# Before the counting build of a graph network on one core: histogram over the edges as loaded, transposes and tile bounds only in the general path, first normalisation beside the histogram

### Which function is being tuned?

```python
def _layernorm(x, axis=-1, eps=1e-05):
    m = jnp.mean(x, axis=axis, keepdims=True)
    v = jnp.var(x, axis=axis, keepdims=True)
    return (x - m) / jnp.sqrt(v + eps)
...
    def _L0_gnn_ref(label, src, dst):
...
        out_deg = jnp.clip(jax.ops.segment_sum(ones, src, num_segments=n), 1.0)
        in_deg = jnp.clip(jax.ops.segment_sum(ones, dst, num_segments=n), 1.0)
        h = label * (out_deg ** (-0.5))[:, None]
        agg = jax.ops.segment_sum(h[src], dst, num_segments=n)
        return agg * (in_deg ** (-0.5))[:, None]
...
    edge_index = jnp.stack([src, dst])
    h = jnp.maximum(_layernorm(x, axis=-1), 0.0)
    x = x + _L0_gnn_ref(h, src, dst)
    h = jnp.maximum(_layernorm(x, axis=-1), 0.0)
    x = x + _L1_gnn_ref(h, edge_index, ...)
    h = jnp.maximum(_layernorm(x, axis=-1), 0.0)
    x = x + _L2_gnn_ref(h, edge_index, ...)
    h = jnp.maximum(_layernorm(x, axis=-1), 0.0)
    x = x + _L3_gnn_ref(h, edge_index, edge_weight1, ...)
    return x
```

### What does the change do?

The edges are loaded in runs of 1563 consecutive edges per partition, and the histogram, the records and the order check are made from them as loaded, without transposes. Transposes, tile bounds and the constants for them are left to the general path, which reads the stored records back. ScalarE fills three of the four record fields. The mean and centring of X go ahead of the histogram on VectorE, the square and the scaled relu go to ScalarE, and the variance and its root lie behind the first 4 of the 28 histogram steps. The transposed attention weights move behind the histogram on TensorE. The product with the degree root is put ahead of the end of the phase, and ScalarE instead of VectorE clears half of the stage. X is loaded through ScalarE's DMA queue. The diff, cut to its core:

```diff
-FULL = (E // BLK) // BLK
+FULL = TILES // BLK
+RUN = -(-E // BLK)
+LAST_RUN = E - (BLK - 1) * RUN
...
+HIST_FIRST = 4
...
-        et, o = view(o, [BLK, 4, G * BLK], fp32)
-        key_t, dst_t, ea_t, srcb_t = (et[:, k, :] for k in range(4))
+        et, o = view(o, [BLK, TILES * 4], fp32)
+        dst_t, ea_t = (et.rearrange("p (t c) -> p t c", c=4)[:, :, k] for k in (1, 2))
...
+        L_xc, o = view(build_at + 32052, [BLK, NB, D], fp32)
+        L_in, o = view(build_at + 58136, [BLK, NB, D], fp32)
...
+            for flat, to, arrived in ((ap['dst'], dst_i, dst_in), (ap['src'], src_i, src_in), (ap['edge_weight1'].rearrange("e o -> (e o)"), ea_raw, ea_in)):
+                sp.dma_start(to[0:BLK - 1, 0:RUN], flat[0:(BLK - 1) * RUN].rearrange("(p e) -> p e", e=RUN)).then_inc(arrived, 16)
+                sp.dma_start(to[BLK - 1:BLK, 0:LAST_RUN], flat[(BLK - 1) * RUN:E].rearrange("(o e) -> o e", o=1)).then_inc(arrived, 16)
+                if to is dst_i:
+                    sp.dma_start(next_i[0:BLK - 2, :], flat[RUN:(BLK - 1) * RUN].rearrange("(p e) -> p e", e=RUN)[:, 0:1],
+                                 allow_slow_non_contiguous=True).then_inc(arrived, 16)
+                    sp.dma_start(next_i[BLK - 2:BLK - 1, :], flat[(BLK - 1) * RUN:(BLK - 1) * RUN + 1].rearrange("(o e) -> o e", o=1)).then_inc(arrived, 16)
...
-            sp.wait_ge(record_ready, 1)
-            rec3 = record.rearrange("p (g e) c -> p g (e c)", g=G)
-            last_tiles = TILES - FULL * BLK
-            sp.dma_start(records[0:FULL * BLK * BLK, :].rearrange("(g p e) c -> p g (e c)", p=BLK, e=BLK), rec3[:, 0:FULL, :]).then_inc(record_out, 16)
-            sp.dma_start(records[FULL * BLK * BLK:TILES * BLK, :].rearrange("(p e) c -> p (e c)", e=BLK), rec3[0:last_tiles, FULL, :]).then_inc(record_out, 16)
+            sp.wait_ge(record_ready, 2)
+            sp.dma_start(records[0:BLK * RUN, :].rearrange("(p e) c -> p (e c)", p=BLK), record[:, 0:RUN, :].rearrange("p e c -> p (e c)")).then_inc(record_out, 16)
+            sp.dma_start(records[BLK * RUN:TILES * BLK, :].rearrange("(p e) c -> p (e c)", p=BLK), record[:, RUN:TILES, :].rearrange("p e c -> p (e c)")).then_inc(record_out, 16)
...
             dve.drain()
-            dve.wait_ge(edges_in, 12 * 16)
-            dst_f = record[:, :, 1]
-            nc.vector.tensor_copy(dst_f, dst_i[:])
-            nc.vector.tensor_copy(srcf[:], src_i[:])
-            nc.vector.tensor_single_scalar(tmp_i[:], src_i[:], 7, ALU.arith_shift_right)
-            dve.drain()
-            nc.vector.tensor_copy(record[:, :, 3], tmp_i[:])
-            dve.drain()
-            nc.vector.tensor_single_scalar(tmp_i[:], src_i[:], BLK - 1, ALU.bitwise_and)
-            nc.vector.scalar_tensor_tensor(record[:, :, 0], dst_f, float(KEY), record[:, :, 3], ALU.mult, ALU.add)
-            nc.vector.tensor_copy(record[:, :, 2], ea_raw[:])
-            dve.drain()
-            nc.vector.tensor_copy(record[:, :, 3], tmp_i[:])
+            dve.drain().then_inc(consts_ready, 1)
+            nc.vector.memset(misfit[:], 0.0)
+            nc.vector.memset(sub_cnt[:], 0.0)
+            dve.wait_ge(dst_in, 64)
+            nc.vector.tensor_single_scalar(ints[:, 0, :], dst_i[:], 7, ALU.arith_shift_right)
+            nc.vector.tensor_single_scalar(ints[:, 1, :], dst_i[:], 3, ALU.arith_shift_right)
+            dve.wait_ge(src_in, 32)
+            nc.vector.tensor_single_scalar(blk_i[:], src_i[:], 7, ALU.arith_shift_right)
+            nc.vector.tensor_single_scalar(low_i[:], src_i[:], BLK - 1, ALU.bitwise_and)
+            dve.drain().then_inc(edges_cast, 1)
+            nc.vector.tensor_single_scalar(ints[:, 2, :], src_i[:], 6, ALU.arith_shift_right)
+            nc.vector.tensor_single_scalar(ints[:, 3, :], src_i[:], HS - 1, ALU.bitwise_and)
+            nc.vector.tensor_single_scalar(ints[:, 1, :], ints[:, 1, :], SUBS - 1, ALU.bitwise_and)
+            nc.vector.tensor_copy(hist_col[:, 1, :], ints[:, 0, :])
+            dve.drain()
+            nc.vector.tensor_copy(hist_col[:, 0, :], ints[:, 2, :])
+            nc.vector.tensor_copy(hist_row[:, 0, :], ints[:, 3, :])
+            nc.vector.tensor_copy(hist_row[:, 1, :], ints[:, 1, :])
+            nc.vector.scalar_tensor_tensor(record[:, :, 0], dst_i[:], float(KEY), blk_i[:], ALU.mult, ALU.add)
             dve.drain().then_inc(record_ready, 1)
-
-            dst3 = dst_f.rearrange("p (g e) -> p g e", g=G)
-            nc.vector.tensor_reduce(tile_lo[:], dst3, AX.X, ALU.min)
-            nc.vector.tensor_reduce(tile_hi[:], dst3, AX.X, ALU.max)
-            nc.vector.memset(hilo[:], 0.0)
-            dve.drain()
-
-            nc.vector.tensor_copy(next_f[:], next_i[:])
-            falls = falls_at.rearrange("p (g e) -> p g e", g=G)
-            nc.vector.tensor_tensor(falls[:, :, 0:BLK - 1], dst3[:, :, 0:BLK - 1], dst3[:, :, 1:BLK], ALU.is_gt)
-            dve.drain()
-            nc.vector.tensor_tensor(falls[:, :, BLK - 1], dst3[:, :, BLK - 1], next_f[:], ALU.is_gt)
-            nc.vector.memset(misfit[:], 0.0)
+            nc.vector.tensor_tensor(falls_at[:, 0:RUN - 1], dst_i[:, 0:RUN - 1], dst_i[:, 1:RUN], ALU.is_gt)
+            nc.vector.tensor_tensor(falls_at[:, RUN - 1:RUN], dst_i[:, RUN - 1:RUN], next_i[:], ALU.is_gt)
             dve.drain()
             nc.vector.tensor_reduce(misfit[:, 0:1], falls_at[:], AX.X, ALU.max)
-            phase_end(dve, 1)
-
-            for g in range(G):
-                nc.vector.tensor_scalar(over[:, 0, :], win_last[:], tile_lo[:, g:g + 1], None, ALU.is_ge)
-                dve.drain()
-                nc.vector.scalar_tensor_tensor(over[:, 1, :], win_first[:], tile_hi[:, g:g + 1], over[:, 0, :], ALU.is_le, ALU.mult)
-                dve.drain()
-                nc.vector.scalar_tensor_tensor(hilo[:, 0, :], over[:, 1, :], tile_up[:, g:g + 1], hilo[:, 0, :], ALU.mult, ALU.max)
-                nc.vector.scalar_tensor_tensor(hilo[:, 1, :], over[:, 1, :], tile_dn[:, g:g + 1], hilo[:, 1, :], ALU.mult, ALU.max)
-                dve.drain()
-            dve.drain().then_inc(hilo_ready, 1)
-            dve.wait_ge(hilo_turned, 1)
-            nc.vector.tensor_reduce(hl_max[:], banks(2, 2)[0:BQ, :].rearrange("p (k n) -> p k n", k=8), AX.X, ALU.max)
-            dve.drain()
...
-            dve.drain()
...
-            dve.wait_ge(group_kept, 2 * G)
-
-            nc.vector.tensor_copy(ints[:, 0, :], dst_t)
-            nc.vector.tensor_copy(ints[:, 1, :], src_t[:])
-            nc.vector.memset(sub_cnt[:], 0.0)
-            dve.drain()
-            nc.vector.tensor_single_scalar(ints[:, 2, :], ints[:, 0, :], 7, ALU.arith_shift_right)
-            nc.vector.tensor_single_scalar(ints[:, 3, :], ints[:, 1, :], 6, ALU.arith_shift_right)
-            dve.drain()
-            nc.vector.tensor_copy(hist_col[:, 1, :], ints[:, 2, :])
-            nc.vector.tensor_copy(hist_col[:, 0, :], ints[:, 3, :])
-            nc.vector.tensor_single_scalar(ints[:, 0, :], ints[:, 0, :], 3, ALU.arith_shift_right)
-            nc.vector.tensor_single_scalar(ints[:, 1, :], ints[:, 1, :], HS - 1, ALU.bitwise_and)
-            dve.drain()
-            nc.vector.tensor_single_scalar(ints[:, 0, :], ints[:, 0, :], SUBS - 1, ALU.bitwise_and)
-            nc.vector.tensor_copy(hist_row[:, 0, :], ints[:, 1, :])
-            dve.drain()
-            nc.vector.tensor_copy(hist_row[:, 1, :], ints[:, 0, :])
-            phase_end(dve, 2)
-
-
...
+            dve.wait_ge(x_in, 32)
+            nc.vector.tensor_reduce(stat[0][:], X[:], AX.X, ALU.add)
+            dve.drain()
+            nc.vector.tensor_scalar(stat[0][:], stat[0][:], 1.0 / D, None, ALU.mult)
+            dve.drain()
+            nc.vector.tensor_tensor(L_xc[:], X[:], per_node(stat[0]), ALU.subtract)
+            dve.drain().then_inc(centred_ready, 1)
+
+            def histogram(first, end):
+
+                with dve.Fori(first, end) as i:
+                    for s in range(2):
+                        dve.wait_ge(hist_used, i * 2 + s + 1)
+                        for k, (hot, of, at, n) in enumerate(((hot_col, hist_col[:, 0], 0, HA), (hot_col, hist_col[:, 1], HA, NB),
+                                                              (hot_row, hist_row[:, 0], 0, HS), (hot_row, hist_row[:, 1], HS, SUBS))):
+                            shape = [BLK, HB // 2, n, 2]
+                            last = nc.vector.tensor_tensor(hot[:, s, :, at:at + n, :], iota_p[:, 0:n, :].unsqueeze(1).broadcast_to(shape),
+                                                           of[:, bass.ds(i * 2 * HB + s * HB, HB)].rearrange("p (q t) -> p q t", t=2).unsqueeze(2).broadcast_to(shape),
+                                                           ALU.is_equal)
+                        last.then_inc(hist_ready, 1)
+
+            histogram(0, HIST_FIRST)
+            dve.wait_ge(squared_ready, 1)
+            nc.vector.tensor_reduce(stat[2][:], L_sq[:], AX.X, ALU.add)
+            dve.drain()
```

(263 more changed lines are left out.)

34 lines of the change are left out of this document (2 added, 32 removed).

### What does the profiler show before the change?

How to read it: one execution, slowest core, us unless ns; L and a number is a source line. 1 busy time by engine, 2 the same in 40 slices (tenths; PEclk the granted TensorE clock), 3 DMA queues, 4 the chain that set the end, 5 groups by cost and what they waited for, 6 DMA issues and landing times.

```text
span 4613.3 us, 65434 instructions
## 1 busy us (share of the span) xinstructions
PE 3886.2 (84%) x19205; PEld 2013.8 (44%) x19206; DVE 3468.0 (75%) x5108; ACT 2894.9 (63%) x3241; POOL 520.5 (11%) x1361
## 2 busy tenths in 40 slices
PE   1554999999993699999969999996999998899998
PEld 1453666666662233333423333332333333455555
DVE  4999888888948699998599999878999997311101
ACT  3003677777762699999769999976999998000001
POOL 1003555555520000000000000000000000000000
PEclk9997999999996899999989999998999999999998
DMA  2002434433442845454244454433445442877876
GB/s 66 0 0 74 136 125 141 153 129 127 153 163 63 143 158 168 157 176 135 91 133 159 155 167 159 148 105 126 154 147 164 152 151 70 250 239 223 244 234 191
DMA packets 632580, 660.81 MB, mean 143 GB/s; under 512 B 149704, under 2 KB 597016, under 8 KB 625082
## 3 DMA queue, kind: packets, MB, share of 16 engines
q1 hardware_dynamic: 613515, 525.67, 38.6%
q10 hardware_dynamic: 18864, 132.47, 7.0%
HBM read 520.70 MB, written 137.34 MB: 143 GB/s over the span
## 4 chain that ended last, share of the span: by engine, by line
PE 18%; issue 13%; DVEq 7%; DVE 7%; ACT 5%; ACTq 0%; DMA 0%; SPq 0%
PE psum L1852 12%; DVE sb_arena L1333 5%; ACT sb_arena L2207 4%; DVEq L1336 4%; DVEq L1296 3%; PE psum L1807 3%; DVE sb_arena L1298 2%; PE psum L1818 1%; ACT psum L2199 1%; PE psum L1898 0%; PE psum L1897 0%; DVE sb_arena L1426 0%; PE psum L1881 0%; PE psum L1879 0%; PE psum L1869 0%
## 5 line engine op out<-in xcount | busy, mean ns | idle before, releaser
L1807 PE MATMUL psum<-sb_arena 128*65 128x448 f32 x4116 | 1729.3, 542 | 187.4 <-DVE sb_arena L1333 175.2
L1333 DVE SCALAR_TENSOR_TENSOR sb_arena<-sb_arena 128x896 f32<-128x896 f32 x1029 | 1071.5, 1088 | 207.8 <-ACT sb_arena L2207 190.3
L2199 ACT ACTIVATE psum<-sb_arena,sb_sj 128x896 f32 (+1 forms) x1029 | 1041.0, 1012 | 216.9 <-PE psum L1785 95.4
L2207 ACT ACTIVATE sb_arena<-psum,sb_sj 128x896 f32<-128x896 f32 x1029 | 1020.7, 992 | 97.5 <-PE psum L1818 97.4
L1298 DVE CUSTOM_DVE_ANT_0 sb_arena<-sb_arena 128x6272 uint8<-128x6272 uint8 (+2 forms) x189 | 990.4, 5240 | 72.0 <-DMA sb_arena<-linked 31.5
L1807 PEld LDWEIGHTS psum<-sb_arena 128*65 128x65 f32 x4116 | 556.9, 138 | 879.9 <-issue 501.8
L947 DVE TENSOR_SCALAR sb_arena<-sb_arena 128x392 f16<-128x392 f16 x2352 | 652.6, 344 | 0.0
L1818 PE MATMUL psum<-sb_arena,sb_ones 128*128 128x448 bf16 x2058 | 567.4, 358 | 46.5 <-ACT sb_arena L2176 25.7
L1852 PE MATMUL psum<-sb_arena 128*128 128x448 f16 (+1 forms) x2744 | 544.8, 359 | 33.1 <-DVE sb_arena L1426 22.5
L1601 PE MATMUL psum<-sb_arena 128*128 128x392 f16 x2352 | 474.8, 338 | 76.3 <-DVE sb_arena L947 66.2
L2021 ACT ACTIVATE sb_arena<-psum 128x784 f16<-128x784 f32 x392 | 323.1, 824 | 294.7 <-PE psum L1601 290.1
(11 more groups left out here) (327 smaller groups left out, 2254.1 us busy)
## 6 DMA issues: line engine op xcount, KB each, us to landing
sb_arena<-counts SPq DMA_DIRECT2D x490, 784.0 KB, 6.5
sb_arena<-linked SPq DMA_DIRECT2D x147, 784.0 KB, 7.7
counts<-sb_arena ACTq DMA_DIRECT2D x56, 1344.0 KB, 4.9
linked<-sb_arena ACTq DMA_DIRECT2D x60, 784.0 KB, 3.4
sb_arena<-records SPq DMA_DIRECT2D x784, 6.0 KB, 1.8
counts<-sb_arena ACTq DMA_DIRECT2D x1, 5488.0 KB, 17.8
records<-sb_arena SPq DMA_DIRECT2D x1, 3072.0 KB, 9.8
counts<-sb_arena ACTq DMA_DIRECT2D x14, 112.0 KB, 1.7
```

The costliest lines, as they stand in the source:

```text
L1333: nc.vector.scalar_tensor_tensor(YE[:, r % RING, :], YE[:, r % RING, :], 1.0, counts_of(g, j), ALU.min, ALU.mult).then_inc(p_ready, 1)
L1807: last = nc.tensor.matmul(psum[0:D + 1, t, 0:HALF], HF[:, r * (D + 1):(r + 1) * (D + 1)], YE[:, r % RING, t * HALF:(t + 1) * HALF], start= ...
L2199: nc.scalar.activation(stage_of(odd, r), of.rearrange("p (t d) -> p t d", t=2), ACT.Relu, bias=sj8[:, r:r + 1], scale=1.0 - SLOPE).then_in ...
L2207: nc.scalar.activation(YE[:, r % RING, :].rearrange("p (t d) -> p t d", t=2), stage_of(odd, r), ACT.Exp, bias=sj2[:, r:r + 1]).then_inc(e_ ...
```

### What were the times without the change?

| | |
|---|---|
| time, median of 3 runs | 4611.78 us (4602.89 to 4616.52) |
| profiled execution | 4615.24 us, span 4613.3 us |
| TensorE matmul busy | 3886.2 us (84%) |
| VectorE busy | 3468.0 us (75%) |
| ScalarE busy | 2894.9 us (63%) |
| GpSimd busy | 520.5 us (11%) |
| mean granted TensorE clock | 0.954 |

### What did the forecast say?

VectorE was taken to bound the serial stretch ahead of the build's first window; 89 us to the histogram's end plus 35 us behind it made 124 us of 4611.8 us, so 4488 us, range 4470 to 4506 us.

### Did it help?

Run time went down by 1.4%.

The changed kernel takes 4547.60 us (median of 4 runs, 4546.39 to 4548.56) against 4612.82 us before, measured beside it: ratio 0.9862, 95% interval 0.9845 to 0.9879. It is 65 us faster where 125 us were forecast, and the time lies 42 us above the upper end of the range. The profiled execution took 4546.39 us.

A forecast was written before the change was run, and what follows sets the result against it.

The forecast's parts named there:

- destinations and sources, read in long runs per partition and issued early, are in at about 10 us: Ahead of the histogram: both edge loads land at about 10 us; before, VectorE started on the edges at 25.3 us.
- integer passes, key, order check and X: VectorE before the histogram: some eleven passes of about 1 us, key and check about 8 us, X about 7 us.
- The histogram was to keep its 203.5 us: VectorE's histogram: starts at about 37 us, 94 us earlier, length kept plus about 5 us for variance and root; net 89 us.
- the way in which the change could have ended slower: ScalarE's work and record transfers slow VectorE's 56 half steps from about 3.6 to 6.1 us, about 4628 us; slower: chance 0.02.
- the way of the run starts through memory: Behind the histogram: the starts' way through memory stays, and hides the degree root and its product.
- The clearing of the stage and the normalisation behind the flag: VectorE from 352.6 us to the split at 387.2 us: clearing (9.2 us) and normalising (25.3 us) leave this stretch, 34.6 us less.

### Why was the prediction wrong?

**The main cause.** The change gained only half of what was forecast because its edge loads each cover 127 partitions, and a load of 127 rows ran at the rate of one of the 16 DMA engines. VectorE waits for two of them, the destinations and the sources: 26 GB/s and a DMA share of 0.06 to 0.07 from 10 to 72 us, one row under way at a time, destinations in at 41.4 us, sources at 71.6 us. The third, the edge weights, cost nothing: ScalarE got them at 102.3 us and had the square ready at 114.0 us, and VectorE read it at 123.3 us without a wait. With each load cut into 112 and 15 rows and nothing else changed, the share rose to all engines (236 GB/s), the sources were in at 15.5 us and the kernel took 4490.6 us instead of 4547.6 us. Cut into 122 and 5 rows it came between: 54 to 58 GB/s, sources at 40.4 us, 4511.0 us. That X's load or the gather of single words stood in the way is out: with both taken from beside the destinations, their load still ran at 25 GB/s and the kernel took 4546.8 us.

The Trainium skill, DMA: Bandwidth & Descriptors, under Why a DMA increments its semaphore by 16 and not by 1, says that a DMA issued by the hardware queues uses the largest number of engines up to 16 that divides the size of the slowest dimension (other than one) of both its sides, and names 127 partitions as a case of one. The traces agree for 127 (26 GB/s, one row at a time) and for 122, whose largest such divisor is 2 (54 GB/s, mostly two rows at a time, the 5 rows and other loads included).

**The step that failed: "destinations and sources, read in long runs per partition and issued early, are in at about 10 us".** The 10 us were an estimate with no row behind them. They need about the rate of the kernel before, where X and the edges came in at 200 GB/s from 5 to 25 us with nearly all engines: at that rate the 1.6 MB of destinations and sources take 8 us. The step took the length of the runs and the early issue for what counts, and left out the number of rows in each DMA: 128 in the main loads before, 127 after. So the histogram started at 94.2 us and not at about 37 us. That is 57 us too late, of the 60 us by which the forecast of 4488 us was missed. With the loads cut into 112 and 15 rows the histogram started at 38.2 us, and the kernel took 4490.6 us, inside the range that was given. That it comes so close is in part luck: even then the sources were in at 15.5 us and not at 10 us, and the passes behind them took 22.7 us and not 27 us.

**What held.** From the sources' arrival to the histogram the prediction put about 27 us (10 to 37 us) of integer passes, key, order check and X; it took 22.7 us (71.56 to 94.21). The histogram was to keep its 203.5 us and take in about 5 us for the variance and the root: it takes 208.9 us (94.21 to 303.08). So ScalarE's square and 49 scaled relus beside it, and the transfer of the records, do not slow VectorE's steps; that was the way in which the change could have ended slower, and it did not occur. Behind the histogram, the way of the run starts through memory was to stay: 17.5 us before (335.05 to 352.59), 15.6 us after (303.08 to 318.67). The clearing of the stage and the normalisation behind the flag were to save 34.6 us (352.59 to 387.19): after the change the split begins right there, at 318.7 us, and that is what is gained. ScalarE clears the stage in 9.34 us beside the split, and nobody waits for it.

**The sum that was measured.** In the two traces: 37.3 us from the earlier start of the histogram (131.51 to 94.21), 5.3 us lost in its length, 1.9 us behind it, 34.6 us from the normalisation: 68.5 us, and the profiled executions differ by 68.9 us. The medians differ by 65.2 us.

### What carries over to other kernels?

Count the rows of every DMA, not only its bytes and the length of its runs: 127 partitions loaded at 26 GB/s, 112 and 15 in two DMAs at 236 GB/s, and the fix is a loop around one load and three counts to wait for. When data are re-laid so that the last partition holds a remainder, cut the rest into pieces whose numbers of rows many engines can share, as 112 and 15 here. In a trace, a DMA share that stays at one sixteenth, and issues on the queue that last 18 to 28 us, are the signs of it.

### What did the runs show of the hardware?

- A load that kept a sixteenth of the DMA engines busy moved 25 to 26 GB/s in rows of 6.2 kB, one row at a time. X's load, spread over the engines in rows of 256 B (198 GB/s and a share of 0.89 from 2 to 10 us), delayed it by 7.5 us beside the destinations and by 7.6 us beside the sources.
- A queue whose engine is behind holds up the issuing engine: SyncE's issue of the last row of the sources lasted 28.29 us, where the same kind of issue with the cut loads took 0.25 us. The load of the first weights was issued at 71.4 us, and at 5.4 us with the cut loads.
- VectorE's small constants run slower beside GpSimd's index patterns, which the change lets overlap. One operation on 65x65 took 2.48 us while GpSimd wrote 2048 columns of indices (2.60 us); before, without that, the same operation took 0.18 us. With the loads cut into 112 and 15 rows it took 0.17 us, but the two operations ahead of it took 3.45 and 3.37 us (0.23 and 0.22 us before) and ended at 8.2 us, with GpSimd's pattern (5.61 to 8.07 us). The timeline of after:

```profile
5.61 2.60 POOL L637 IOTA sb_arena<- 128x2048 bf16 x1
5.77 2.48 DVE L783 TENSOR_SCALAR sb_unscale<-sb_ident 65x65 f32<-65x65 f32 x1
```

  The Trainium skill, SBUF — State Buffer, under Terms, describes a pair of ports that the two engines share and that one of them holds for a whole instruction. The rows fit that, but no run here tried it by itself. It costs the changed kernel nothing, since VectorE waits for the destinations until 41.4 us.
